# The second MoE's front: weight copies between roots, shared products ahead of routing, the other half's choice ahead of the pairs

**Profiler page.** One profiled execution on the slowest core, in us unless ns is written; L12 is line 12 of the kernel. 1 busy time (PEld: TensorE's weight loads), 2 busy tenths in 40 slices (PEclk: granted clock), 3 DMA queues, 4 the chain that ended last, 5 costly groups with the idle time before them and its releaser, 6 DMA issues.

```text
span 1450.6 us, 30615 instructions
## 1 busy us (share of the span) xinstructions
PE 1316.1 (91%) x11828; PEld 1086.5 (75%) x11828; DVE 1006.8 (69%) x2371; ACT 608.0 (42%) x1025; POOL 599.2 (41%) x480
## 2 busy tenths in 40 slices
PE   3889999756999999999998999999999998986998
PEld 2459987445788888888887788888878784886974
DVE  5855563758877877876777777878778684653745
ACT  6326654411423423433443433433343666554541
POOL 4766321741332332332433434345336345073625
PEclk9899999878999999999999999999999999998999
DMA  9988796920000000000001000000000247466845
GB/s 332 357 265 261 236 329 202 308 76 2 2 1 2 2 2 1 2 1 2 33 12 59 2 1 16 2 16 16 2 16 30 82 142 290 140 217 196 263 139 152
DMA packets 115211, 152.55 MB, mean 105 GB/s; under 512 B 12288, under 2 KB 97664, under 8 KB 115072
## 3 DMA queue, kind: packets, MB, share of 16 engines
q1 hardware_dynamic: 100672, 114.93, 24.1%
q0 software_dynamic: 12288, 33.57, 7.1%
q10 hardware_dynamic: 2112, 2.10, 0.4%
HBM read 77.56 MB, written 73.01 MB: 104 GB/s over the span
## 4 chain that ended last, share of the span: by engine, by line
PE 58%; DVE 14%; POOL 2%; issue 2%; ACT 2%; DMA 1%; SPq 0%; DVEq 0%; ACTq 0%
PE l_w_ps L84 9%; PE l_w_ps L86 8%; PE l_w_ps L85 8%; DVE l_probs L2050 5%; PE l_banks L2311 4%; PE l_rm_ps L2343 3%; PE l_banks L84 2%; PE l_banks L85 2%; PE l_banks L86 2%; POOL rows L806 2%; PE l_rm_ps L2336 2%; DVE l_f_lo L2081 1%; PE b_t_ps L1298 1%; PE b_gu_ps L84 1%; PE l_rm_ps L84 1%
## 5 line engine op out<-in xcount | busy, mean ns | idle before, releaser
L2050 DVE TENSOR_TENSOR l_probs<-l_banks,l_past 128x512 f32<-128x512 f32 x256 | 160.2, 684 | 33.7 <-PE l_banks L2311 33.5
L1810 ACT ACTIVATE l_act_f<-l_w_ps,l_ffn_b 128x512 f32<-128x512 f32 x120 | 82.6, 689 | 169.1 <-PE l_w_ps L86 164.4
L1901 POOL TENSOR_TENSOR l_g_lo<-l_q,l_g_hi 128x1024 fp32r<-128x1024 f32 x16 | 38.2, 2388 | 264.9 <-ACT l_g_hi L1801 264.9
L84 PE MATMUL l_w_ps<-l_w_hi,l_f_hi 128*128 128x256 f32 x496 | 144.2, 291 | 3.6 <-DVE l_f_lo L2081 2.2
L85 PE MATMUL l_w_ps<-l_w_lo,l_f_hi 128*128 128x256 f32 x496 | 139.7, 282 | 0.0
L86 PE MATMUL l_w_ps<-l_w_hi,l_f_lo 128*128 128x256 f32 x496 | 139.7, 282 | 0.0
L815 POOL DMA_INDIRECT a_picked<-rows,a_pos_i x64 | 64.7, 1012 | 93.4 <-issue 71.9
L84 PE MATMUL l_w_ps<-l_b_hi,l_w_hi 128*128 128x512 f32 x240 | 102.5, 427 | 0.3 <-ACT l_f_hi L1811 0.3
L1888 POOL TENSOR_TENSOR l_q_wide<-l_q,l_pair_mask 128x1024 f32<-128x1024 f32 x32 | 60.1, 1897 | 103.3 <-DVE l_q L2028 103.3
L84 PEld LDWEIGHTS l_w_ps<-l_w_hi,l_f_hi 128*128 128x128 f32 x496 | 93.4, 188 | 10.1 <-DVE l_f_lo L2081 7.3
L2081 DVE TENSOR_TENSOR l_f_lo<-l_act_f,l_f_hi 128x512 fp32r<-128x512 f32 x128 | 86.0, 703 | 18.6 <-ACT l_f_hi L1811 18.5
(11 more groups left out here) (426 smaller groups left out, 4018.5 us busy)
## 6 DMA issues: line engine op xcount, KB each, us to landing
rows<-a_zeros SPq DMA_DIRECT2D x16, 1024.0 KB, 13.7
a_xb<-rows SPq DMA_DIRECT2D x46, 256.0 KB, 3.3
rows<-a_yb SPq DMA_DIRECT2D x46, 256.0 KB
b_xb<-rows SPq DMA_DIRECT2D x46, 256.0 KB, 3.2
rows<-b_yb SPq DMA_DIRECT2D x46, 256.0 KB, 3.1
a_w_in<-in_moe_w SPq DMA_DIRECT2D x15, 384.0 KB, 12.7
low_dram<-a_w_lo SPq DMA_DIRECT2D x15, 384.0 KB, 3.9
b_w_lo<-low_dram SPq DMA_DIRECT2D x15, 384.0 KB, 9.2
```

Of the source, the lines that this page charges most:

```text
L84: tensor.matmul(out, w_hi, x_hi, start=start, stop=False)
L1810: nc.scalar.activation(act_f[:, f, :], hidden_ps(b, f), ACT.Gelu, bias=ffn1_b[:, b.layer, f:f + 1]).then_inc(act_done, 1)
L2050: dve.tensor_tensor(probs[c % 2][:, r * w:(r + 1) * w].rearrange("p (h n) -> p h n", n=P), banks[:, r, :].rearrange("p (h n) -> p h n", n= ...
```

**Timings so far.**

- median of 3 runs: 1457.33 us
- profiled execution, its own time: 1452.39 us
- its span: 1450.6 us
- TensorE (PE) busy: 1316.1 us, 91%
- VectorE (DVE) busy: 1006.8 us, 69%
- ScalarE (ACT) busy: 608.0 us, 42%
- GpSimd (POOL) busy: 599.2 us, 41%
- mean granted TensorE clock: 0.974 of full speed

**Reference program.**

```python
x = x + 0.5 * ffn(layernorm(x))
x = x + attn(layernorm(x))
x = x + 0.5 * ffn(layernorm(x))          # the second MoE

def ffn(flat):                           # 4096 tokens, E = 16, TOPK = 2
    probs = softmax(flat @ router_w + router_bias)
    top_w, top_i = top_k(probs, 2)
    norm_w = top_w / (sum(top_w) + 1e-6)
    combine = sum(one_hot(top_i, E) * norm_w[..., None], axis=1)
    routed = combine[:, E - 1:E] * flat
    for e in range(E - 1):
        y = silu(flat @ gate_w[e]) * (flat @ up_w[e]) @ down_w[e]
        routed = routed + combine[:, e:e + 1] * y
    gate = causal_conv(hidden_states, conv_w)          # 3 taps
    shared = silu(gate) * (hidden_states @ shared_up_w) @ shared_down_w
    return shared + routed
```

**Change tried.** Parts of each queue of the second MoE are put in another order, and two waits of the retention block's last feed-out are cut finer.

- ScalarE: the copies of weights, five and three at a time between the last square roots of the retention block, become one at a time there, and the others are spread over the front; the square root for tiles 6 and 7 stands ahead of the first shared gate; a one-column Exp is issued ahead of the real one; the last two copies come after the first `high_x`.
- VectorE: the statistics of tiles 6 and 7 stand ahead of the first shared product; both rounds of `choose` and the `mark` of the second half are run ahead of the pairs; `rest` begins with `plan`, and takes its steps in pairs 3 and 4 too.
- TensorE: the second shared tile is computed ahead of routes 1 and 2; tile 7 is turned into `t_ps` and no longer into `acc_ps`; the second shared product's output comes after routes 3 and 4; the first two blocks are turned before the third shared output; the count of the second half moves from pair 4 to pair 0.
- Retention block: the last feed-out waits for each of its eight inputs by itself; in the step before it, a third column of four is fed out ahead of the turn.

```diff
@@ -282,7 +282,7 @@
                 return low_ps if t > FRONT else t_ps
             if begins:
                 return (t_ps, gu_ps)[t % 2]
-            return (t_ps, gu_ps, t_ps, gu_ps, t_ps, acc_ps, gu_ps, acc_ps)[t]
+            return (t_ps, gu_ps, t_ps, gu_ps, t_ps, acc_ps, gu_ps, t_ps)[t]
 
         def columns(t):
             if t >= FRONT:
@@ -718,36 +718,40 @@
                 exponent(0)
                 yield
                 root(1)
-                for n in GROUPS[0]:
-                    high_weights(n)
                 yield
                 normalise(4)
                 yield
+                high_weights(3)
+                yield
                 normalise(5)
-                yield
-                for n in GROUPS[1]:
-                    high_weights(n)
+                high_weights(4)
                 yield
                 evacuate(4)
                 evacuate(5)
+                for n in range(5, 8):
+                    high_weights(n)
+                root(2)
                 warm(ACT.Silu)
                 shared_gate(0)
-                root(2)
-                warm(ACT.Silu)
                 normalise(6)
                 normalise(7)
                 shared_gate(1)
                 evacuate(6)
                 evacuate(7)
+                for n in range(0, 2):
+                    high_weights(n)
                 take_logits(1)
-                for n in GROUPS[2]:
-                    high_weights(n)
+                warm(ACT.Exp)
+                high_weights(2)
                 exponent(1)
                 warm(ACT.Silu)
+                for n in range(8, PIECES - 2):
+                    high_weights(n)
                 shared_gate(2)
-                for n in GROUPS[3]:
+            high_x(0)
+            if ends:
+                for n in range(PIECES - 2, PIECES):
                     high_weights(n)
-            high_x(0)
             high_x(1)
             for n in range(NPAIRS):
                 gate(n)
@@ -1038,9 +1042,6 @@
                     dve.tensor_scalar_add(slots[:, cols, NE], token[:, cols], float((NBLKS[b] - START[b]) * P)).then_inc(slots_set, 1)
 
             def rest():
-                yield from choose(1, 1)
-                mark(1)
-                yield
                 yield from plan(1)
                 yield
                 yield from place(1)
@@ -1118,30 +1119,33 @@
                 yield
                 invert(1)
                 yield
-                shared_product(0)
                 statistics(6)
                 statistics(7)
                 invert(2)
-                add_shared(0)
                 weigh(0)
+                shared_product(0)
                 run(place_blocks(0))
                 shared_product(1)
+                add_shared(0)
+                soften(1)
                 add_shared(1)
-                soften(1)
                 share(1)
+                run(choose(1, 0))
+                run(choose(1, 1))
+                mark(1)
                 shared_product(2)
-                run(choose(1, 0))
-                add_shared(2)
                 later = rest()
             low_x(0)
             low_x(1)
+            if ends:
+                add_shared(2)
             combined = 0
             for n in range(NPAIRS):
                 product(n)
                 if n + 2 < NPAIRS:
                     low_x(n + 2)
                 low_h(n)
-                if ends and n not in (3, 4):
+                if ends:
                     next(later, None)
                 if n >= COMBINE_FROM and combined < PARTS[0]:
                     combine(combined)
@@ -1236,7 +1240,7 @@
                     if t == 6:
                         pe.wait_ge(sh_done, 1)
                     if t == 7:
-                        pe.wait_ge(shared_added, 1)
+                        pe.wait_ge(sh_done, 2)
                 for k in range(KD):
                     for s in range(SUB):
                         last = pe.transpose(turned(t, late)[:, k, s * P:(s + 1) * P], normal(t * SUB + s)[:, k * P:(k + 1) * P], ident[:, :])
@@ -1282,7 +1286,7 @@
 
             def shared_gate(t):
                 ps = (gu_ps, t_ps)[t % 2]
-                pe.wait_ge(xT_done, t + 1 + LATE if t >= FRONT else NT if begins else 4 + 2 * t)
+                pe.wait_ge(xT_done, t + 1 + LATE if t >= FRONT else NT if begins else (4, 5, 7)[t])
                 pe.wait_ge(halo_done, t + 1)
                 if begins and t == 1:
                     pe.wait_ge(lgT_done, len(BATCHES))
@@ -1316,8 +1320,6 @@
                     pe.wait_ge(y_done, NPAIRS)
                 else:
                     pe.wait_ge(shared_added, t)
-                if ends and t == 1:
-                    pe.wait_ge(xT_done, NT)
                 for s in range(SUB):
                     last = pe.matmul(shared_ps[:, s, :], hidden(t)[:, s * P:(s + 1) * P], w_sh[:, down_at:down_at + D],
                                      start=True, stop=True)
@@ -1327,8 +1329,10 @@
                 pe.wait_ge(loaded[n % XB], 16 * (n // XB + 1))
                 if n >= 2:
                     pe.wait_ge(x_lo_done, n - 1)
+                elif begins:
+                    pe.wait_ge(sh_done, FRONT)
                 else:
-                    pe.wait_ge(sh_done, FRONT)
+                    pe.wait_ge(xT_done, NT)
                 for j in range(2):
                     for k in range(KD):
                         a = (j * KD + k) * P
@@ -1427,40 +1431,39 @@
                 shared_in(0)
                 turn(4)
                 turn(5)
+                shared_in(1)
                 route(1)
                 route(2)
                 shared_down(0)
-                shared_in(1)
                 turn(6)
                 turn(7)
-                shared_down(1)
                 route(3)
                 route(4)
-                shared_gate(2)
+                shared_down(1)
                 turn_logits(1)
-                shared_up(2)
-                shared_down(2)
+                shared_in(2)
             if begins:
                 for n in (POOL_LO - 1, PIECES - 1):
                     low_ready(pe, n)
-            else:
+            turn_x(0)
+            turn_x(1)
+            if ends:
+                shared_down(2)
                 pe.wait_ge(low_in, 16 * PIECES)
                 pe.wait_ge(act_hi_done, PIECES)
-            turn_x(0)
-            turn_x(1)
             load_at(0)
             for n in range(NPAIRS):
                 load_at(n + 1)
                 gateup(n, at_w[n])
                 if n + 2 < NPAIRS:
                     turn_x(n + 2)
+                if ends and n == 0:
+                    count(1)
                 if n == NPAIRS - 1:
                     turn(FRONT, True)
                 if n >= 1:
                     down(n - 1, at_w[n - 1])
                 turn_h(n)
-                if ends and n == 4:
-                    count(1)
             down(NPAIRS - 1, at_w[NPAIRS - 1])
             turn(FRONT + 1, True)
             shared_in(FRONT)
@@ -2371,13 +2374,15 @@
                     last.then_inc(ffn1_done, 1)
 
                 def feed_out(b, subs=range(SUB)):
-                    pe.wait_ge(f_hi_done, KF * (b.n + 1))
+                    if b.n < final.n:
+                        pe.wait_ge(f_hi_done, KF * (b.n + 1))
                     if is_number(b, NT * b.layer):
                         weights_ready(pe, b.layer, FFN2)
                     for s in subs:
                         t = slice(s * P, (s + 1) * P)
                         for f in range(KF):
                             if s == 0:
+                                pe.wait_ge(f_hi_done, KF * b.n + f + 1)
                                 pe.wait_ge(f_lo_done, KF * b.n + f + 1)
                             last = split3(pe, fed_ps(b, s), f_hi[:, f, t], f_lo[:, f, t], w2_hi[:, f, :], w2_lo[:, f, :],
                                           f == 0, f == KF - 1)
@@ -2437,8 +2442,9 @@
                         next(moe)
                         feed_out(b, range(1, 2))
                         next(moe)
+                        feed_out(b, range(2, SUB - 1))
                         turn_b(a)
-                        feed_out(b, range(2, SUB))
+                        feed_out(b, range(SUB - 1, SUB))
                         return
                     turn_a(after(a, 1))
                     if b is not None:
```

**Predicted.** The prediction took one queue after another to set the pace, with TensorE bounding pairs and tail. Gains of 13.6 us at the half and 6.5 us in the front, 20.1 us together, gave 1437 us, range 1430 to 1446.

**Effect.** Faster: a run takes 1.6% less time than it did.

The kernel takes 1436.20 us (median of 4 runs, 1430.13 to 1437.46) against 1458.05 us before (median of 4, 1456.79 to 1459.94). The ratio is 0.9841, with a 95% interval of 0.981 to 0.9872: 21.9 us faster.

The account below looks back on a forecast made before the run.

Parts of the forecast that it names:

- 32 rows: Second half of the second MoE: GpSimd scatters these after its slots are placed, the last landing near 1310.4 us.
- The wait at the half: At the second half's first load, TensorE waits 13.6 us behind queued stores; forecast to go, with little margin.
- 15 us of advance: Placing of the second half's slots ends in pair 3 instead of pair 8, at some 3 us a pair.
- four waits of TensorE: Last feed-out to first pair: 1.40, 1.25, 3.20 and 0.64 us, 6.5 us to go or be replaced at about that worth.
- the one at the last feed-out: TensorE waits 1.40 us for the last feed-out's inputs; feed-out was to start on the first piece instead of the last.
- the other three waits: TensorE waits 1.25 us for a turned tile, 3.20 for the third shared product, 0.64 for the first pair's low part.
- copies leaving the roots: In the front, copies no longer stand between the last roots; part of the 6.5 us, no size of its own.
- fewer waits of the shared products: In the front, shared products for tiles 1 and 2 need fewer waits; part of the 6.5 us, no own size.
- The expectation for the spread copies alone: First shared matmul to first pair, in the kernel before: 39 to 41 us, or by its rival 42.5 to 44.5 us.
- The second choice: Ahead of the pairs: adds some 2.7 us to VectorE, in time that TensorE spends on the third shared tile.
- The sum: Gain over the whole kernel: 13.6 us at the half plus 6.5 us in the front, 20.1 us.
- The way to a slower kernel that it named: Late copies and early choice hold the first pair by 15 us or more, giving 1461 us; chance of slower 0.03.

**Why the prediction was right.**

**The main cause.** The other half's slots (the places of its rows, which its scatter needs) are placed sooner. Before, they were placed 29.6 us into the pairs; the half's 32 scatters of 128 rows each (about 40 us; the prediction calls them 32 rows) ended so late that the half's first load stood for 18.6 us in the queue of loads and stores, ScalarE waited 14.3 us for a store behind it and TensorE 13.6 us for what ScalarE and VectorE then make. Changed, they are placed at 14.2 us, the load stands for 3.8 us and TensorE's wait is gone. With only the placing put back to 29.0 us, and the whole rest of the change kept, the wait is back at 13.8 us and 15.5 us of the 21.9 us gain are lost. With placing two pairs (5.6 us) late, the wait is 4.6 us. And the early choice alone, in the kernel before, wins 11.1 us.

**The wait at the half.** The prediction took 15 us of advance against a wait of 13.6 us, from the chain of waits and the pairs' cadence; measured were 15.35 us, and the 13.6 us went. It called the margin small, and it is: 1.0 us, by the two runs that placed later. What it left out was the clock behind the wait. Before, the granted clock was 0.54 for 4.4 us after the wait, worth 2.0 us, and that comes back too: from pair 0 to the end the kernel gained 16.3 us, not 13.6. Another 0.5 us is a wait in pair 0 that is gone. The Trainium skill, in "TensorE: Matmul & The Clock Gate", section "What's actually happening", says that the array's clock is throttled by default and that activity releases it, with two levels, 1.2 and 2.4 GHz. This case agrees: the stretch at 0.50 behind the wait in the run with placing put back is the lower level, the pairs of the changed kernel at 1.00 are the upper, and the values between, such as 0.54, are means of stretches with both.

**The front.** The prediction counted 6.5 us for four waits of TensorE, the one at the last feed-out among them. Measured were 1.2 us at the feed-out and 5.9 us between the first shared tile and pair 0, 7.1 us in all. The 1.2 us belong to the feed-out: the stretch ahead of the first shared tile took 92.26 to 92.35 us in the three kernels with the old feed-out, each with the wait of 1.40 us, and 91.05 to 91.18 us in the four with the new one, where it is gone; the two edits of the feed-out weren't taken apart. The 5.9 us came out near the 5.1 us of the other three waits by luck in part. New waits of 2.28 us took their place, which by itself would have left 2.8 us. Two waits that the prediction didn't count, of 1.05 and 0.82 us, went as well, and the matmuls took 1.2 us less: behind the wait of 3.20 us the granted clock was 0.65 for 4.8 us, and there is no such stretch in the changed front.

**The reason given for the front** was too simple. It put the gain down to copies leaving the roots and to fewer waits of the shared products, as if each were worth something by itself. The front took 44.6 us with old copies and old order, 53.7 us with the copies spread alone, 44.0 us with the new order and the old copies, and 38.7 us with both. (The new order is that of TensorE and VectorE together, the early choice in it; its parts weren't tried one by one.) Spread copies stand in front of shared gates: in the old order TensorE then waited 3.0 and 6.9 us for the first and the third shared product, instead of 0.8 and 3.2 us. In the new order it has the whole second shared tile (about 7 us) to compute beside the copies ahead of the first gate. The new order in turn needs tile 4 early, and the old copies kept it back by 2.9 us; but of that only 0.5 us came from the five copies between the roots, the step that the prediction named, and the rest from three others, which waited 3.08 us for their weights to land. The expectation for the spread copies alone missed this as well: it allowed no loss, and the kernel lost 8 us (ratio 1.0055).

**The second choice.** The prediction put its 2.7 us on VectorE into time that TensorE spends on the third shared tile. In the old front it was not hidden: there the first pair started 2.4 us later. In the changed front it is hidden in part: ScalarE's third gate is done at 1227.76 us, VectorE comes to its product at 1229.27 us, when the choice is done, and of these 1.5 us TensorE, which turns the first blocks meanwhile, waits 0.80.

**The sum.** 13.6 + 6.5 = 20.1 us were forecast; the stages gained 16.3 + 5.9 + 1.2 = 23.4 us in the two traces, and the timed runs 21.9 us. The term that was mis-sized most is the one at the half, 2.7 us too small, 2.0 us of it by the clock. That the forecast of 1437 us met the measured 1436.2 us so closely is luck in part, since the timed runs gained 1.5 us less than the stages of the two traces; where those 1.5 us went is open. The way to a slower kernel that it named, copies and choice holding the first pair, is real but smaller than its 15 us: each of the two alone, put into the kernel before, does that, by 9.0 and 2.4 us.

**What to carry to other kernels.**

A wait in the middle of a saturated stretch is traced back through the queue that stood still to the work that should have been done earlier, here small VectorE steps that were taken one a pair; moved forward, every microsecond counted in full until the wait was gone, and nothing after that. Filler work such as copies belongs where the consumer of that engine's next result is busy for longer than the filler takes: almost the same list of copies won 5.2 us with one order of TensorE and cost 9.0 us with another. Filler that itself had to wait for a load held back all that stood behind it on its engine, here by 3.08 us. Add to every wait that is long enough to lower the granted clock what the matmuls behind it lose.

**What the runs showed of the hardware.**

The granted clock fell behind short waits too. Behind the wait of 13.6 us it was 0.54 for 4.4 us, behind 4.59 us 0.72 for 6.1 us, behind 3.20 us 0.65 for 4.8 us, behind 3.00 us 0.62 for 4.4 us and, with the copies put back, behind 2.25 us 0.65 for 4.9 us; eight matmuls behind a wait of 3.01 us took 3.78 us against 1.99. Through the waits of 1.00 and 0.80 us in the changed front it stayed at 1.00.

A switch of ScalarE's function table cost its 1.28 us and nothing more, as in the timeline of ACT in the changed kernel:

```profile
1204.88 0.30 ACT L563 ACTIVATE level_std<-level_mv,eps 128x8 f32<-128x8 f32 x1
1205.20 1.28 ACT L556 ACT_TABLE_LOAD   x1
1206.49 0.20 ACT L556 ACTIVATE b_warm_out<-eps 128x1 f32<-128x1 f32 x1
```

The load starts 0.02 us behind the root and the next instruction 0.01 us behind the load. The Trainium skill, in "ScalarE: Activation LUTs", section "What ACT_TABLE_LOAD costs", gives 1283 ns for the load, which agrees, and 1380 ns more for a drain, which this trace doesn't show.

The code ahead of the first mark, nearly the same in all, took from 1100.79 to 1110.84 us in the seven profiled executions, a difference almost half as large as the gain. Part of it is TensorE's wait in the first MoE for the low part of the hidden rows (`a_bh_lo`), 1.3 us in the kernel before, 3.6 us in the changed one and 4.1 to 7.0 us in the others; the rest is open. Cutting the traces at marks keeps it out of the stages.
